# Causal attention of a two-layer decoder: four score products in one burst instead of two pairs

## The chip, the cores and the metric

The kernel runs on one core of a Trainium2 chip. A core has a matrix engine (TensorE, PE in the profile), a vector engine (VectorE, DVE), an activation engine (ScalarE, ACT), GpSimd (POOL) and SyncE (SP), which issues transfers. Each has its own queue of instructions and they meet only through semaphores. The metric is the device time of one execution in microseconds (us): the median of three runs before is 1012.23, from 1009.91 to 1012.77.

## The reference

Input are 16 sequences of 128 tokens with 128 features, and a context of the same size. Two layers follow each other, each with self attention, attention over the context and a mixture of eight experts. What matters here lies in layer 0: an attention over the context with 16 heads of width 8 (the cross half below), and behind it, inside the feed-forward part, a causal self attention with 16 heads of width 8:

```
q, k, v = split(layernorm(x) @ Wqkv + bqkv)                # 16 heads x 8
scores  = einsum('bqhd,bkhd->bhqk', q, k) / sqrt(8)
scores  = where(key <= query, scores, lowest number)
out     = einsum('bhqk,bkhd->bqhd', softmax(scores), v) @ Wo + bo
```

For one sequence the scores are 16 heads x 128 queries x 128 keys.

## The kernel before

Both narrow attentions are one software pipeline over 32 batches: sixteen sequences of the cross half (stage X0 in the code), then the same sixteen of the causal half (C0). An engine's program is a function `..._narrow` (PE's at L817, ACT's at L921, POOL's at L996, DVE's at L1053) with an `iteration(i)` that does one step of several batches: scores of batch i + 1, transposes, values and the way back of batch i, the output projection of batch i - 1, and the projections of batches i + 2 to i + 4. `paired` (L767) writes some iterations out and puts others into hardware loops: for the causal scores iterations 15 and 16 are written out, 17 to 26 are in a loop, 27 to 30 are written out. Nothing plans the order of the work: it is the order of the lines in each function, and the semaphores.

Heads are taken four at a time. POOL writes `wide` (L1041), which holds the keys of a head group masked so that one product of 32 contracted rows gives four heads' scores, 128 x 512 numbers in one PSUM bank. There are four such groups g, on rows 32g to 32g + 31 of `qT` and `wide`, and banks 0 to 3 take their results. For the causal half a second product onto the same bank, an identity times `future` in bf16, adds a very low number wherever the key lies behind the query (L837); I call it the mask. `scores(half)` (L823) issues groups 0 and 1 and their masks, then groups 2 and 3 and theirs, and each half raises `score_ps`.

DVE follows half by half in `soften` (L1062): the maximum `peak` (L1071), then `probs` = scores - peak (L1075), which raises `shifted`; that is what frees the two banks. Between the two halves and around them DVE's list has, in this order: the end of the softmax of batch i - 1 (`den` L1099, `merged` L1104), `normed` for batch i + 4 and the moments for batch i + 5 (L1080, L1084, L1087), `soften(0)`, `y` and its moments, `soften(1)`, the add to `y` (L1143). ACT takes exponentials (L932) and copies out of PSUM. PE goes on with `turn` (L857, transposes of the probabilities), L882 (values), L893 to L911 (transposes and projections) and L916 (transposes of the heads, on which `den` waits).

The semaphore `shifted` counts halves: before, half 0 of a batch waits for half 0 of the batch before it, half 1 for half 1.

Of the kernel before, what the change touches and what calls it, by code (L numbers as in the profile page):

```python
# [39 lines left out]
G = H // HG  # L40
# [32 lines left out]
def later(b, n):  # L73

    return not isinstance(b, int) or b >= n
# [36 lines left out]
def decoder(nc, a, out):  # L112
    with ExitStack() as ctx:
# [672 lines left out]
        def batch(i, s, only=None):  # L786

            if s is None:  # L790
                s, i = (X0, i) if i < NB else (C0, i - NB)
                if not 0 <= i < NB:
                    return None, None
            return (s, i) if only in (None, s) else (None, None)

        def since(s, b, n):

            return s is C0 or later(b, n)
# [18 lines left out]
        def pe_narrow(pe):  # L817
            after_previous(pe, X0.n)

            def iteration(i, par, within):  # L820
                p0, p1 = par, 1 - par

                def scores(half):  # L823
                    s, b = batch(i + 1, within)
                    if not s:
                        return
                    if half == 0:
                        pe.wait_ge(s["q"], b + 1 + s.past["q"])
                        pe.wait_ge(s["masked"], b + 1 + s.past["masked"])
                    if since(s, b, 1):  # L830
                        pe.wait_ge(s["shifted"], 2 * (b - 1) + half + 1 + s.past["shifted"])
                    for g in (2 * half, 2 * half + 1):
                        r = slice(32 * g, 32 * g + 32)
                        mm = nc.tensor.matmul(bank[:, g, :], qT[p1][r, :], wide[p1][r, 0:HG, :], start=True, stop=s.cross)  # L834
                    if not s.cross:
                        for g in (2 * half, 2 * half + 1):
                            mm = nc.tensor.matmul(bank[:, g, :], ident16[:, :], future[:, :, :], start=False, stop=True)  # L837
                    mm.then_inc(s["score_ps"], 1)

                def turn(g):  # L840
# [17 lines left out]
                    mm.then_inc(s["turn_ps"], 1)  # L858

                scores(0)  # L860
                scores(1)
                turn(0)
                turn(1)
                s, b = batch(i - 1, within)
# [7 lines left out]
                s, b = batch(i, within)  # L872
# [12 lines left out]
                s, b = batch(i + 4, within)  # L885
# [8 lines left out]
                s, b = batch(i - 1, within)  # L894
# [3 lines left out]
                s, b = batch(i + 2, within)  # L898
# [6 lines left out]
                s, b = batch(i + 3, within)  # L905
# [6 lines left out]
                s, b = batch(i, within)  # L912
# [1403 lines left out]
```

## Time and profile before

| what | value |
|---|---|
| median of three runs | 1012.23 us |
| the profiled execution | 1010.38 us |
| its span on the core | 1008.6 us |
| PE busy | 793.1 us, 79% |
| DVE busy | 662.6 us, 66% |
| ACT busy | 514.8 us, 51% |
| POOL busy | 420.4 us, 42% |
| L834, score products of both halves | 60.5 us |
| chain that ended last, share of PE | 56% |

The span is the time between the first and the last instruction on the core; the execution has 1.78 us around it. A busy share is an average over stages that differ; the causal half lies between 218 and 360 us of the span. In timelines each row is a start, a duration, and a number of instructions that run together as one piece; an f32 product is two instructions, so two products are "x4". Products overlap, so the start of the next piece says more than the end printed for this one. Windows give start and end, the length, the busy time and instructions of PE, PEld (weight loads), DVE, ACT and POOL in that order, the granted clock as a share of the full one, and the transfers. Brackets give how long the engine sat idle before, and which instruction released it.

### The profile page before, as it was taken

What the parts mean: (1) busy time and instruction counts of PE and PEld (TensorE: products, weight loads), DVE (VectorE), ACT (ScalarE), POOL (GpSimd) and SP (SyncE); (2) the same over time, 40 slices, a digit from 0 to 9 for tenths busy, and PEclk for the clock granted to TensorE, in tenths of its full rate; (3) what the DMA queues carried; (4) which work ended last, traced back from release to release, by engine and by line L of the source; (5) the groups of instructions that cost most, each with busy time, mean ns of one, the idle gap of its engine ahead of it and who ended that gap; (6) DMA issues with size and microseconds to landing.
All of it is one profiled execution on the core that took longest, in us unless ns stands there. A gap on an engine that the chain in (4) does not pass through costs nothing.

```text
span 1008.6 us, 20690 instructions
## 1 busy us (share of the span) xinstructions
PE 793.1 (79%) x6564; PEld 643.7 (64%) x6564; DVE 662.6 (66%) x1650; ACT 514.8 (51%) x1219; POOL 420.4 (42%) x535
## 2 busy tenths in 40 slices
PE   4656799999999984899477699999999972867730
PEld 3545466665555574788344589988988961766730
DVE  3865699998888747666377577567567667544434
ACT  2433588777777633455333365565665540433433
POOL 3241465663333112842367133332332330787743
PEclk9977699999999967999788999999999985899985
DMA  7500000000000010222111111100000010111141
GB/s 214 163 0 9 11 12 10 3 2 2 0 0 0 3 41 13 65 64 51 40 30 31 30 51 46 47 26 3 5 3 23 1 43 1 41 42 41 45 100 45
DMA packets 45681, 34.29 MB, mean 34 GB/s; under 512 B 5362, under 2 KB 40890, under 8 KB 45612
## 3 DMA queue, kind: packets, MB, share of 16 engines
q1 hardware_dynamic: 40268, 23.85, 8.1%
q0 software_dynamic: 4768, 9.32, 3.7%
q8 instruction: 36, 0.59, 0.3%
q10 hardware_dynamic: 576, 0.26, 0.1%
q14 instruction: 33, 0.27, 0.1%
HBM read 25.61 MB, written 8.26 MB: 34 GB/s over the span
## 4 chain that ended last, share of the span: by engine, by line
PE 56%; DVE 15%; issue 9%; POOL 7%; ACT 5%; DMA 5%; DVEq 1%; SPq 0%; POOLq 0%; ACTq 0%
PE bank L1462 6%; PE bank L1423 5%; PE bank L834 5%; PE bank L857 5%; PE bank L1796 4%; PE bank L882 3%; PE bank L1448 3%; DMA xb<-xn,row_from 3%; PE bank L1805 3%; PE bank L1479 3%; PE bank L1435 3%; POOL xb L1919 2%; PE bank L837 2%; POOL yo L1925 2%; DVE lane_hot L2091 2%
## 5 line engine op out<-in xcount | busy, mean ns | idle before, releaser
L1876 ACT ACTIVATE hidden<-bank,wring 128x128 f32<-128x128 f32 x312 | 89.2, 369 | 145.2 <-PE bank L1796 145.2
L1581 POOL TENSOR_TENSOR probs<-probs,den 128x512 f32<-128x512 f32 x64 | 65.9, 1042 | 161.0 <-DVE den L1618 161.0
L1919 POOL DMA_INDIRECT xb<-xn,row_from x78 | 82.8, 1062 | 93.6 <-DVE row_from L2099 56.0
L2117 DVE COPY wring<-wall 128x1156 f32 x78 | 65.9, 844 | 59.7 <-DVE ys L2134 53.5
L1796 PE MATMUL bank<-xT,wring 128*128 128x128 f32 x624 | 91.1, 291 | 6.5 <-DVE xT L2124 4.0
L940 ACT ACTIVATE probsT<-bank 128x512 f32<-128x512 f32 x128 | 69.7, 595 | 49.5 <-PE bank L857 48.3
L1796 PEld LDWEIGHTS bank<-xT,wring 128*128 128x128 f32 x624 | 79.7, 200 | 14.1 <-DVE xT L2124 10.3
L1805 PE MATMUL bank<-wring,hidden 128*128 128x128 f32 x624 | 83.9, 278 | 0.7 <-ACT hidden L1876 0.7
L1071 DVE TENSOR_REDUCE peak<-bank 128x8 f32<-128x1024 f32 x64 | 77.8, 1215 | 7.8 <-PE bank L834 4.7
L1075 DVE TENSOR_TENSOR probs<-bank,peak 128x1024 f32<-128x1024 f32 x64 | 78.3, 1224 | 5.7
L857 PE MATMUL bank<-ident,probs 128*128 128x128 f32 x512 | 70.0, 280 | 10.6 <-ACT probsT L940 7.1
L857 PEld LDWEIGHTS bank<-ident,probs 128*128 128x128 f32 x512 | 56.7, 142 | 33.7 <-issue 12.0
L1805 PEld LDWEIGHTS bank<-wring,hidden 128*128 128x128 f32 x624 | 77.4, 195 | 1.1 <-ACT hidden L1876 1.1
L1616 DVE TENSOR_REDUCE den<-probs 128x4 f32<-128x512 f32 x64 | 43.2, 674 | 47.1 <-ACT probs L1506 47.1
L932 ACT ACTIVATE probs<-probs 128x1024 f32<-128x1024 f32 x64 | 68.0, 1063 | 5.6 <-DVE probs L1075 5.6
L1462 PE MATMUL bank<-bothT,x_m 128*128 128x128 f32 x512 | 64.2, 285 | 0.7 <-ACT bothT L1551 0.7
L1462 PEld LDWEIGHTS bank<-bothT,x_m 128*128 128x128 f32 x512 | 61.0, 196 | 3.7 <-issue 2.4
L834 PE MATMUL bank<-wide,qT 32*128 32x512 f32 x256 | 60.5, 670 | 0.4 <-DVE probs L1075 0.2
L1423 PEld LDWEIGHTS bank<-bothT,wide 128*128 128x128 f32 x512 | 59.6, 192 | 1.4
L1603 DVE TENSOR_REDUCE peak<-bank 128x4 f32<-128x512 f32 x64 | 43.7, 684 | 25.0 <-PE bank L1423 25.0
L1423 PE MATMUL bank<-bothT,wide 128*128 128x128 f32 x512 | 59.7, 275 | 0.0
L1506 ACT ACTIVATE probs<-probs 128x512 f32<-128x512 f32 x64 | 40.0, 626 | 29.7 <-DVE probs L1607 29.7
(323 smaller groups left out, 1797.7 us busy)
## 6 DMA issues: line engine op xcount, KB each, us to landing
wall<-in_L_ffn_fc_w SPq DMA_DIRECT2D x16, 256.0 KB, 5.3
wall<-in_L_ffn_W SPq DMA_DIRECT2D x16, 256.0 KB, 3.1
yo<-ys SPq DMA_DIRECT2D x39, 64.0 KB
ctx_rows<-in_ctx SPq DMA_DIRECT2D x32, 64.0 KB, 1.8
xn<-m_normed SPq DMA_DIRECT2D x8, 256.0 KB, 2.3
xb<-xn,row_from POOLq DMA_INDIRECT x78, 2.6
y<-yo SPq DMA_DIRECT2D x4, 256.0 KB
tokensT<-yo SPq DMA_DIRECT2D x4, 256.0 KB
```

The costliest lines, as they stand in the source:

```text
L834: mm = nc.tensor.matmul(bank[:, g, :], qT[p1][r, :], wide[p1][r, 0:HG, :], start=True, stop=s.cross)
L857: mm = nc.tensor.transpose(quarters(4 + g % 2)[:, j, :], probs[p0][:, HG * g + j, :], ident[:, :])
L932: nc.scalar.activation(pr, pr, ACT.Exp, scale=s.scale).then_inc(s["probs"], 1)
L940: nc.scalar.activation(probsT[:, HG * g:HG * g + HG, :], quarters(4 + g % 2), ACT.Copy).then_inc(s["probsT"], 1)
L1071: nc.vector.tensor_reduce(peak[p1][:, hs], pair, AX.X, ALU.max).then_inc(s["chain"], 1)
L1075: nc.vector.tensor_tensor(probs[p1][:, hs, :], pair, peak[p1][:, hs].unsqueeze(2).to_broadcast([P, 2 * HG, P]), ALU.subtract).then_inc(s[" ...
L1423: mm = nc.tensor.matmul(quarters(g)[:, j, :], wide[p1][:, HG * g + j, :], bothT[p1][:, 1, :], start=True, stop=True)
L1462: mm = nc.tensor.matmul(quarters(4 + g % 2)[:, j, :], x1_m[:, HG * g + j, :], bothT[p0][:, 0, :], start=True, stop=True)
L1796: mm = nc.tensor.matmul(quarters(j % 2)[:, f, :], wring[:, j % WR, f * P:(f + 1) * P], xT[:, j % TR, :], start=True, stop=True)
L1805: mm = nc.tensor.matmul(bank[:, 6 + j % 2, 0:P], hidden[:, j % HR, f, :], wring[:, j % WR, FF + f * P:FF + (f + 1) * P], start=f == 0, sto ...
L1876: ins = nc.scalar.activation(hidden[:, j % HR, f, :], quarters(j % 2)[:, f, :], ACT.Gelu, bias=wring[:, j % WR, 2 * FF + P + f:2 * FF + P ...
L1919: nc.gpsimd.indirect_dma_start(xb[:, j % XR, :], None, xn[s.layer], bass.IndirectOffsetOnAxis(ap=row_from[:, j:j + 1], axis=0)).then_inc(s ...
```

## The change

In the causal half all four score products are issued in the first call of `scores`, followed by the masks of groups 0 and 1; the second call issues only the masks of groups 2 and 3. As the products of groups 2 and 3 now come with the first call, that call waits for both halves of the batch before (`2 * b`), and the second call waits for nothing. The cross half keeps its code.

```diff
@@ -827,9 +827,15 @@
                     if half == 0:
                         pe.wait_ge(s["q"], b + 1 + s.past["q"])
                         pe.wait_ge(s["masked"], b + 1 + s.past["masked"])
-                    if since(s, b, 1):
-                        pe.wait_ge(s["shifted"], 2 * (b - 1) + half + 1 + s.past["shifted"])
-                    for g in (2 * half, 2 * half + 1):
+                    if s.cross:
+                        if since(s, b, 1):
+                            pe.wait_ge(s["shifted"], 2 * (b - 1) + half + 1 + s.past["shifted"])
+                        groups = (2 * half, 2 * half + 1)
+                    else:
+                        if half == 0:
+                            pe.wait_ge(s["shifted"], 2 * b + s.past["shifted"])
+                        groups = range(G) if half == 0 else ()
+                    for g in groups:
                         r = slice(32 * g, 32 * g + 32)
                         mm = nc.tensor.matmul(bank[:, g, :], qT[p1][r, :], wide[p1][r, 0:HG, :], start=True, stop=s.cross)
                     if not s.cross:
```

The new code is six lines longer, so L834 becomes L840, L837 becomes L843 and L857 becomes L863. On PE, at the first written-out round of the causal half (`wide` and `qT` are the operands of a score product, `future` and `ident` those of a mask, `probs` is what the transposes take), the order before was:

```order
L916 MATMUL bank<-ident,headsT 128x128 x3
L834 MATMUL bank<-wide,qT 128x512 [waits narrow_shifted,narrow_masked,narrow_q]
L834 MATMUL bank<-wide,qT 128x512
L837 MATMUL bank<-future,ident 128x512 x2
L834 MATMUL bank<-wide,qT 128x512 [waits narrow_shifted]
L834 MATMUL bank<-wide,qT 128x512
L837 MATMUL bank<-future,ident 128x512 x2
L857 MATMUL bank<-ident,probs 128x128 [waits narrow_both,narrow_clean]
```

And in the changed kernel PE has at the same place:

```order
L922 MATMUL bank<-ident,headsT 128x128 x3
L840 MATMUL bank<-wide,qT 128x512 [waits narrow_shifted,narrow_masked,narrow_q]
L840 MATMUL bank<-wide,qT 128x512 x3
L843 MATMUL bank<-future,ident 128x512 x4
L863 MATMUL bank<-ident,probs 128x128 [waits narrow_both,narrow_clean]
```

The second pair of products has moved ahead of the first masks, and its wait is gone; the one wait for `shifted` that is left asks for both halves. In the hardware loop PE computes the semaphores' values as it goes; before, the start of a causal round in it was:

```order
L831 ISA [waits narrow_masked,narrow_q]
L834 MATMUL bank<-wide,qT 128x512 [waits narrow_shifted]
L834 MATMUL bank<-wide,qT 128x512
L837 MATMUL bank<-future,ident 128x512 x2
L831 REGISTER_ALU
L834 MATMUL bank<-wide,qT 128x512 [waits narrow_shifted]
L834 MATMUL bank<-wide,qT 128x512
L837 MATMUL bank<-future,ident 128x512 x2
```

Now it is:

```order
L836 ISA [waits narrow_masked,narrow_q]
L840 MATMUL bank<-wide,qT 128x512 [waits narrow_shifted]
L840 MATMUL bank<-wide,qT 128x512 x3
L843 MATMUL bank<-future,ident 128x512 x4
L851 ISA
L861 REGISTER_ALU [waits narrow_probs]
```

One register instruction between the pairs has gone, and one has moved behind the masks. The other engines' instructions stand in the order in which they stood.

## Rows read from the trace of the kernel before

**Rows 1.** Windows, S to S, rounds 16, 17-26, 27-29: length, busy, PEclk, DMA, GB/s.

```profile
227.07:235.37 8.30, 8.07 (x76) 4.93 (x75) 7.49 (x16) 5.86 (x13) 3.04 (x6) 1.00 0.02 4
235.37:318.59 83.22, 81.23 (x741) 49.13 (x741) 71.66 (x130) 58.53 (x121) 30.39 (x60) 1.00 0.00 0
318.59:343.49 24.90, 23.84 (x218) 14.21 (x217) 18.41 (x27) 17.56 (x37) 3.95 (x5) 1.00 0.01 2
```

**Rows 2.** Chain of waits, round 26: start us, length us, what.

```profile
310.42 1.06 PE bank L834 x4
311.48 0.54 PE bank L837 x2
```

**Rows 3.** Timeline of PE, round 15: start us, us, engine, line, operation, operands.

```profile
218.77 1.13 PE L834 MATMUL bank<-wide,qT 32*128 32x512 f32 x4
219.83 0.60 PE L837 MATMUL bank<-future,ident 128*128 128x512 bf16 x2
...
221.42 0.61 PE L837 MATMUL bank<-future,ident 128*128 128x512 bf16 x2
221.87 1.04 PE L857 MATMUL bank<-ident,probs 128*128 128x128 f32 x8
```

**Rows 4.** Timeline of PE in the cross half: four products together, then a pair.

```profile
155.19 1.16 PE L834 MATMUL bank<-wide,qT 32*128 32x512 f32 x8
156.28 1.09 PE L857 MATMUL bank<-ident,probs 128*128 128x128 f32 x8
...
197.59 1.13 PE L834 MATMUL bank<-wide,qT 32*128 32x512 f32 x4 [0.20 <-DVE probs L1075]
198.65 1.09 PE L857 MATMUL bank<-ident,probs 128*128 128x128 f32 x8
```

**Rows 5.** Timeline of DVE, from round 25's first peak to round 26's.

```profile
303.76 1.23 DVE L1071 TENSOR_REDUCE peak<-bank 128x8 f32<-128x1024 f32 x1
...
308.64 1.22 DVE L1075 TENSOR_TENSOR probs<-bank,peak 128x1024 f32<-128x1024 f32 x1
...
310.46 0.26 DVE L1099 RECIPROCAL den<-bank 128x16 f32<-128x16 f32 x1 [0.40 <-PE bank L916]
...
311.05 0.65 DVE L1080 TENSOR_SCALAR normed<-y,moments,rstd 128x128 f32 x1
...
312.17 1.23 DVE L1071 TENSOR_REDUCE peak<-bank 128x8 f32<-128x1024 f32 x1
```

**Rows 6.** Timeline of DVE, rounds 14 to 16.

```profile
218.61 1.22 DVE L1075 TENSOR_TENSOR probs<-bank,peak 128x1024 f32<-128x1024 f32 x1
...
220.64 0.34 DVE L1080 TENSOR_SCALAR normed<-y,moments,rstd 128x128 f32<-128x128 f32 x1
...
221.43 1.19 DVE L1071 TENSOR_REDUCE peak<-bank 128x8 f32<-128x1024 f32 x1
...
226.04 1.22 DVE L1075 TENSOR_TENSOR probs<-bank,peak 128x1024 f32<-128x1024 f32 x1
...
229.10 1.19 DVE L1071 TENSOR_REDUCE peak<-bank 128x8 f32<-128x1024 f32 x1
```

**Rows 7.** Timeline of DVE: the shift that released the pair of rows 4.

```profile
196.31 1.22 DVE L1075 TENSOR_TENSOR probs<-bank,peak 128x1024 f32<-128x1024 f32 x1
```

**Rows 8.** Timeline, round 25: its first product, and POOL's wide at its end.

```profile
302.04 1.13 PE L834 MATMUL bank<-wide,qT 32*128 32x512 f32 x4
...
310.58 1.04 POOL L1041 TENSOR_TENSOR wide<-kT,slot_of 128x512 f32<-128x512 f32 x1 [2.14 <-ACT kT L969]
```

**Rows 9.** Timeline of DVE, round 27.

```profile
320.29 1.23 DVE L1071 TENSOR_REDUCE peak<-bank 128x8 f32<-128x1024 f32 x1 [0.35 <-PE bank L837]
...
323.94 1.22 DVE L1075 TENSOR_TENSOR probs<-bank,peak 128x1024 f32<-128x1024 f32 x1
```

**Rows 10.** Timeline of DVE, round 30.

```profile
348.84 1.22 DVE L1075 TENSOR_TENSOR probs<-bank,peak 128x1024 f32<-128x1024 f32 x1
...
350.65 0.29 DVE L1143 TENSOR_TENSOR y<-bank,y 128x128 f32<-128x128 f32 x1 [0.59 <-PE bank L897]
```

## The prediction

> **What bounds the kernel now.** I read the windows of the causal stage first, then the chain of waits, then the timelines of TensorE (PE) and VectorE (DVE) for single rounds. A round is one iteration of the pipe; S is the start of its first score product. Causal scores are computed in rounds 15 to 30; 17 to 26 run in a hardware loop, the others are written out. The reader is to see in the windows that ten loop rounds take 83.22 us, 8.32 each, that PE is busy 81.23 us of them and DVE 71.66 us, and that the granted clock is 1.00 all along [rows 1]. In the chain the score products and masks of a round are themselves links: 1.06 us for a pair of products, 0.54 for its two masks, both twice [rows 2]. DVE waits for PE: den sat idle 0.40 us for TensorE's transposes [rows 5]. So PE sets the round, but DVE has little left: 7.17 us of busy time in 8.32, and gaps between dependent instructions on top. What DVE needs for a round decides how much of a saving on PE arrives.
>
> **What the change takes from PE.** Before, S to the first transpose of probabilities is 221.87 - 218.77 = 3.10 us [rows 3]. The masked-key products contract over 32 rows, one head group per 32-row strip of the array. The cross half of the same pipe shows both arrangements with the same shapes: a pair alone took 198.65 - 197.59 = 1.06 us to the next instruction, all four together 156.28 - 155.19 = 1.09 [rows 4]. So the third and fourth product cost 0.03 us if they stand directly behind the first two. Masks: two take 221.87 - 221.42 = 0.45 us up to the transposes, so four cost 0.90, and 0.99 if the second two cost the 0.54 that a pair has as a link of the chain [rows 2, 3]. New: 1.09 + 0.90 = 1.99, which is 1.11 less (1.02 by the other end). PE alone needs 8.30 us a round in the written-out rounds (8.30 in the first window, 24.90 for three in the last [rows 1]); it would then need 7.19. Everything behind the scores on PE (transposes, values, projections) keeps its order and moves forward by that amount within the round.
>
> **What the change adds: a wait at the head.** The first pair of products needed only the first half of the previous batch shifted by DVE; now it needs both halves. Queued behind this wait on PE are the four masks and all transposes of the round; DVE's next peak waits for them in turn. No product can now run beside DVE's last shift, so a loop closes: last shift ends, PE computes scores, DVE takes the peak, and so on to its last shift. Its parts:
> - shift to PE: a product held by a shift began at 197.59, the shift ended at 196.31 + 1.22 = 197.53, so 0.06 us [rows 4, 7]
> - S to the first peak: 320.29 - 318.59 = 1.70 in round 27, where DVE had sat waiting for the masks [rows 1, 9]; 0.03 more for the burst, and I take 1.75
> - first peak to end of last shift in a loop round: 308.64 - 303.76 + 1.22 = 6.10 [rows 5]
>
> Together 7.91 us. DVE's own list, peak to peak, is 312.17 - 303.76 = 8.41 less the 0.40 of waiting: 8.01 [rows 5]. But that contains a normed of 0.65 us where 0.34 is seen with GpSimd (POOL) out of the way [rows 5, 6]; with the short one it is 7.70.
>
> Which of the two normed costs will it be? In the round that began with S = 302.04, POOL's wide ran from 310.58 to 311.62, over the start of normed at 311.05 [rows 5, 8]. It waits for kT, which comes behind PE's projections, and so began 8.54 us behind S. With PE's 1.11 gone it begins at S + 7.43 and ends at S + 8.47; normed begins at S + 1.75 + (311.05 - 303.76 - 0.40) = S + 8.64. It misses wide by 0.17 us and should be short. The bounds of the round are therefore 7.70 (DVE's list short and the loop somewhat less than sized) and 8.01 (normed still held), and I take the loop, 7.91, which lies between.
>
> The Trainium skill, SBUF — State Buffer, section Who interferes with whom, says of exactly this pair that VectorE and GpSimd share one port pair as an exclusive lock: whoever begins first holds it for its whole instruction, and the other stands still. The trace agrees: normed ended 0.08 us behind wide. By that rule a wide still running would hold normed to its end, a round of up to 8.01 and 1003.2 us; finished before, it would cost nothing and leave the sum below as it is.
>
> **The sum**, round by round.
> - Round 15 starts late. S was 218.77 while the previous shift (218.61 + 1.22) ended at 219.83 [rows 3, 6]: PE really ran beside it. Now S is 219.89, 1.12 later. The peak comes at 219.89 + 1.75 = 221.64, against 221.43.
> - DVE needs 226.04 - 221.43 + 1.22 = 5.83 from this peak to the end of its last shift [rows 6], so round 16 has S = 227.53 against 227.07; PE would be ready at 219.89 + 7.19 = 227.08. Its peak is at 229.28 (229.10 before) and round 17 starts at 229.28 + 5.83 + 0.06 = 235.17 against 235.37: 0.20 gained.
> - Ten loop rounds of 7.91: S of round 27 is 314.27 against 318.59, 4.32 gained.
> - Rounds 27 to 29 have no statistics for later batches on DVE. Peak to end of the last shift is 323.94 - 320.29 + 1.22 = 4.87 [rows 9], so the loop is 6.68, below PE's 7.19: the full 1.11 each, 3.33.
> - Round 30 ends in DVE's add to y, which came 350.65 - 343.49 = 7.16 behind S. TensorE's part comes 1.11 earlier, but the last shift ended at 348.84 + 1.22 = 350.06, 6.57 behind S [rows 1, 10]; with 0.05 more for the burst 0.54 is gained, and DVE is late next.
>
> Together 4.32 + 3.33 + 0.54 = 8.19 us. The profiled execution took 1010.38 us (a span of 1008.6 and 1.78 around it), which is 1.85 below the median of 1012.23. The sum gives 1002.2 on its own run and 1004.0 from the median; I forecast 1003.0, between them. DVE, ACT and POOL lose and gain no instruction. ACT's exponentials and copies keep their order; they now start earlier behind a round's S, and ACT, with 58.53 us busy in 83.22, covers that [rows 1]. A wait that ACT newly runs into would cost its own length per round.
>
> **Rivals.**
> - DVE holds the round where it is: with register work and waits that the sum misses, a loop round stays near 8.32. Then 0.20 + 3.33 + 0.54 = 4.07 are left: 1006.3, or 1008.2 from the median. For it: both of DVE's bounds are within 0.6 us of the present round. Against it: den still waited for PE [rows 5], so DVE was not yet the bound. Chance 0.14.
> - PE's saving arrives whole, because DVE can do with 7.19: 16 x 1.11 - 1.12 for the late start is 16.6, so 993.8. Against it: that would be DVE almost without a gap. Chance 0.05.
> - The stage ends earlier but what follows does not, or the gain is lost in other waits: 1010 to 1012. Against it: what follows works on the rows of y that DVE's add completes [rows 10]. Chance 0.07.
> - Slower: four strips do not overlap behind the masks as they do in the cross half, and the burst takes two pairs' time, 2.12. The same loop then has 8.94 a round: 6.2 lost in ten rounds, about 1.9 at the head, nothing gained at the end, some 1018 to 1019. It decides from a loop round of 8.32 + 4.07/10 = 8.73, a burst of 1.91. For it: the serial loop between PE and DVE is new. Against it: the 1.09 of the same four products [rows 4]. Chance 0.04.
>
> **How the numbers follow.** My forecast has 0.70 and spans 7.70 to 8.01 a round, 1000.1 to 1003.2 on the profiled run and up to 1005 from the median. Adding most of the first rival and half a microsecond for the end gives 999.5 to 1007.5. About 0.3%, 3 us, is what a measurement of this kernel can tell from no change. Faster by more: 0.70 + 0.14 + 0.05 = 0.89; within: 0.07; slower: 0.04.
>
> **What would show it.** In the changed profile the eight passes of a causal round's products should stand together in about 1.1 us and four masks behind them; PE should sit idle ahead of them, released by DVE's shift (L1075's counterpart), some 0.7 us in each loop round; den should no longer wait for PE; loop rounds should be 7.9 us and rounds 27 to 29 7.2. Wrong would be a burst over 1.3 us, no idle time on PE ahead of the burst, normed still over 0.5 us together with loop rounds over 8.1, or a new wait of ACT inside the round.

## The result, and the profile after

The changed kernel took 997.06 us (median of five runs, 996.53 to 999.18), where the kernel before took 1012.23. Compared run against run the ratio is 0.9862, interval 0.9846 to 0.9878: about 14 us less. The forecast was 1003.0 with 999.5 as its lower end, so the kernel became faster, as forecast, and by more than the forecast's range allows. The profiled execution after took 997.06 us with a span of 995.3.

I read the changed stage first. Windows of the profile after, S to S, for rounds 17 to 26 and 27 to 29 (length, then busy time and instructions of PE, PEld, DVE, ACT, POOL, granted clock, transfers), against [rows 1]:

```profile
233.53:312.43 78.90, 68.54 (x731) 47.11 (x741) 69.67 (x132) 59.13 (x122) 30.55 (x61) 1.00 0.00 0
312.43:333.87 21.44, 19.90 (x214) 13.59 (x217) 17.30 (x26) 16.71 (x33) 3.29 (x5) 1.00 0.01 2
```

Ten loop rounds take 7.89 us each, where they took 8.32 and the forecast said 7.91; the three behind them take 7.15 each, against 8.30 before and 7.19 forecast. PE is busy 68.54 us of the 78.90, DVE now 69.67: PE has idle time that it did not have. Where it sits is seen in PE's timeline, first in round 15 (to be held against [rows 3]), then in loop round 25:

```profile
218.15 1.14 PE L840 MATMUL bank<-wide,qT 32*128 32x512 f32 x8 [1.14 <-DVE probs L1081]
219.45 0.81 PE L843 MATMUL bank<-future,ident 128*128 128x512 bf16 x3 [0.16 <-issue]
220.10 1.04 PE L863 MATMUL bank<-ident,probs 128*128 128x128 f32 x8
...
304.45 1.14 PE L840 MATMUL bank<-wide,qT 32*128 32x512 f32 x8 [0.65 <-DVE probs L1081]
305.75 0.81 PE L843 MATMUL bank<-future,ident 128*128 128x512 bf16 x3 [0.16 <-issue]
```

The eight passes stand in one piece of 1.14 us, and the transposes begin 220.10 - 218.15 = 1.95 behind the burst's start, where they began 3.10 behind it. Three masks are listed of four, but the loads of their weights in the same round are four:

```profile
219.22 0.55 PEld L843 LDWEIGHTS bank<-future,ident 128*128 128x128 bf16 x4 [0.76 <-issue]
```

In the whole stage there are 64 loads beside 48 products. So the record of each round's first mask is missing, which makes PE's 68.54 us above some 2 us too low, and the idle 0.16 ahead of the masks is no real gap: the three take 220.10 - 219.45 = 0.65, 0.22 each, which puts the first of four some 1.08 behind the burst's start, where the forecast had 1.09.

PE sits idle 0.65 us ahead of the loop round's burst until DVE's shift. DVE's and POOL's rows of the same round, against [rows 5] and [rows 8]:

```profile
303.17 1.23 DVE L1081 TENSOR_TENSOR probs<-bank,peak 128x1024 f32<-128x1024 f32 x1
...
304.51 0.25 DVE L1105 RECIPROCAL den<-bank 128x16 f32<-128x16 f32 x1
...
305.09 0.41 DVE L1086 TENSOR_SCALAR normed<-y,moments,rstd 128x128 f32 x1
...
306.17 1.23 DVE L1077 TENSOR_REDUCE peak<-bank 128x8 f32<-128x1024 f32 x1
...
311.05 1.23 DVE L1081 TENSOR_TENSOR probs<-bank,peak 128x1024 f32<-128x1024 f32 x1
```

```profile
303.97 1.04 POOL L1047 TENSOR_TENSOR wide<-kT,slot_of 128x512 f32<-128x512 f32 x1 [0.99 <-ACT kT L975]
```

The loop of the forecast can be read off: the shift ends at 303.17 + 1.23 = 304.40, the burst starts 0.05 later, the peak 1.72 behind that, and the round's last shift ends 311.05 + 1.23 - 306.17 = 6.11 behind the peak; together 7.88. `den` has lost its wait for PE. `wide` ends at 305.01, just ahead of `normed` at 305.09, which is short (0.41, where it was held to 0.65).

DVE's last shift of the cross half, the rows that end round 30, against [rows 10], with S at 333.87, and the last add to `y` of the stage:

```profile
216.78 1.23 DVE L1081 TENSOR_TENSOR probs<-bank,peak 128x1024 f32<-128x1024 f32 x1
...
339.23 1.22 DVE L1081 TENSOR_TENSOR probs<-bank,peak 128x1024 f32<-128x1024 f32 x1
340.37 0.28 DVE L1149 TENSOR_TENSOR y<-bank,y 128x128 f32<-128x128 f32 x1
...
351.22 0.29 DVE L1149 TENSOR_TENSOR y<-bank,y 128x128 f32<-128x128 f32 x1 [1.58 <-PE bank L903]
```

Before, that last add was:

```profile
361.65 0.29 DVE L1143 TENSOR_TENSOR y<-bank,y 128x128 f32<-128x128 f32 x1 [1.73 <-PE bank L897]
```

So the stage did what was forecast. Counted from the cross half's last shift (218.61 before, 216.78 after), round 30's add to `y` came 132.04 us later before and 123.59 later after: 8.45 gained, 8.19 forecast. The profiled executions differ by 13.3 us. Of the rest, 1.83 lies ahead of that shift, in unchanged code. The other 3 lie behind the stage, where neither forecast nor [rows 1] looked. Windows of PE there (length, busy time and instructions of PE, granted clock, share and GB/s of transfers), before:

```profile
350.94:356.60 5.66, 4.23 (x55) 1.00 0.16 46
356.60:361.60 5.00, 2.00 (x8) 0.77 0.20 56
361.60:364.60 3.00, 2.62 (x13) 0.50 0.23 67
...
376.60:379.60 3.00, 3.00 (x15) 0.50 0.00 0
379.60:382.60 3.00, 2.75 (x35) 0.98 0.03 5
```

and after:

```profile
345.20:348.20 3.00, 1.86 (x30) 1.00 0.03 5
348.20:351.20 3.00, 1.12 (x3) 0.87 0.31 87
351.20:354.20 3.00, 2.64 (x13) 0.50 0.24 69
...
357.20:360.20 3.00, 3.00 (x16) 0.50 0.27 79
360.20:363.20 3.00, 2.91 (x25) 0.93 0.00 0
```

In the pipe's last batches PE waits most of the time (2.00 busy in 5.00 us, 1.12 in 3.00), and the granted clock falls to half, the 1.2 GHz level (at about 359.3 before and 350.4 after, by the shares in these rows). The next stage, the routing to the experts, begins with dense PE work, and that work runs at half clock: until about 379.7 before, until about 360.6 after. PE's timeline there, before:

```profile
362.00 2.82 PE L1729 MATMUL bank<-ident,m_normed 128*128 128x128 f32 x12 [0.38 <-DVE y L1143]
364.61 3.42 PE L1738 MATMUL bank<-gate_w,tokensT 128*128 128x8 f32 x16
...
370.48 3.42 PE L1738 MATMUL bank<-gate_w,tokensT 128*128 128x8 f32 x16
373.75 6.31 PE L1751 MATMUL bank<-ident,wall 128*128 128x128 f32 x28
379.90 0.22 PE L1766 MATMUL bank<-both,before 128*128 128x136 bf16 x1
```

and after (the same lines, six later):

```profile
351.56 2.82 PE L1735 MATMUL bank<-ident,m_normed 128*128 128x128 f32 x12 [0.39 <-DVE y L1149]
354.18 3.42 PE L1744 MATMUL bank<-gate_w,tokensT 128*128 128x8 f32 x16
...
360.05 2.14 PE L1744 MATMUL bank<-gate_w,tokensT 128*128 128x8 f32 x16
...
366.54 0.22 PE L1772 MATMUL bank<-both,before 128*128 128x136 bf16 x1
```

I call the time from the first L1729 to L1766 the gate work. The first pieces cost the same, the second set of gate logits (L1738 before, L1744 after) 2.14 instead of 3.42. The gate work took 17.90 us before and 14.98 after. Nothing in its code was changed.

### The profile page after: what moved, and what is told of

It reads as the page before. It is cut to its first block, busy times and chain, and to the rows that moved or that the text cites. A ratio compares the mean times of both kernels' runs of the same rounds, so it can differ in the third digit from the quotient of the medians.

```text
span 995.3 us, 20684 instructions
## 1 busy us (share of the span) xinstructions
PE 769.0 (77%) x6548; PEld 636.3 (64%) x6564; DVE 662.1 (67%) x1650; ACT 514.3 (52%) x1219; POOL 419.7 (42%) x535
## 4 chain that ended last, share of the span: by engine, by line
PE 46%; DVE 23%; issue 11%; POOL 8%; ACT 5%; DMA 5%; DVEq 1%; SPq 0%; POOLq 0%; ACTq 0%
PE bank L1468 6%; PE bank L1429 5%; DVE peak L1077 4%; PE bank L1802 4%; PE bank L1454 3%; PE bank L1811 3%; PE bank L1485 3%; DMA xb<-xn,row_from 3%; PE bank L840 3%; PE bank L1441 3%; DVE probs L1081 2%; PE bank L863 2%; POOL xb L1925 2%; PE bank L888 2%; DVE lane_hot L2097 2%
## 5 line engine op out<-in xcount | busy, mean ns | idle before, releaser
L2123 DVE COPY wring<-wall 128x1156 f32 x78 | 69.1, 886 | 59.6 <-DVE ys L2140 53.4
L863 PEld LDWEIGHTS bank<-ident,probs 128*128 128x128 f32 x512 | 56.5, 142 | 33.7 <-issue 12.2
L863 PE MATMUL bank<-ident,probs 128*128 128x128 f32 x512 | 69.7, 280 | 10.7 <-ACT probsT L946 6.7
L1026 POOL TENSOR_SCALAR_AFFINE_SELECT probs<-probs 128x1024 f32<-128x1024 f32 x32 | 35.0, 1093 | 36.9 <-ACT probs L938 34.8
```

What stands on the lines that cost most here:

```text
L863: mm = nc.tensor.transpose(quarters(4 + g % 2)[:, j, :], probs[p0][:, HG * g + j, :], ident[:, :])
L2123: V.tensor_copy(wring[:, j % WR, :], wall[:, bass.ds(e * WCOL, WCOL)]).then_inc(s["copied"], 1)
```

## The experiments

For each profile I give two lengths: the stage, from the start of the cross half's last shift (in unchanged code) to the last add to `y` (L1143), which takes in the two iterations behind round 30, and the gate work. The last column is not of the profile alone: it is the granted clock over the whole span, the median of all runs of that kernel (for before, of the 57 runs that stood beside the experiments).

| kernel | median us | ratio to before (95%) | stage us | gate work us | clock, all runs |
|---|---|---|---|---|---|
| before | 1012.23 | 1 | 143.0 | 17.9 | 0.907 |
| before_again | 1009.96 | 1.000 (0.9986 to 1.0014) | 143.0 | 17.9 | 0.909 |
| wait_only | 1007.26 | 0.9976 (0.9955 to 0.9996) | 143.8 | 12.5 | 0.9125 |
| before_delay | 1010.6 | 1.0003 (0.9987 to 1.002) | 143.5 | 12.6 | 0.909 |
| before_warm | 1002.58 | 0.993 (0.9915 to 0.9944) | 142.6 | 12.5 | 0.916 |
| after | 997.06 | 0.9862 (0.9846 to 0.9878) | 134.4 | 15.0 | 0.912 |
| after_again | 997.9 | 0.9864 (0.9836 to 0.9892) | 134.3 | 12.9 | 0.912 |
| order_only | 997.02 | 0.9864 (0.9841 to 0.9887) | 133.7 | 12.5 | 0.911 |
| after_delay | 1003.79 | 0.9949 (0.9929 to 0.9968) | 136.2 | 17.8 | 0.9055 |
| after_warm | 997.18 | 0.9876 (0.9859 to 0.9893) | 134.1 | 11.6 | 0.9145 |
| masks_first | 997.31 | 0.9868 (0.9847 to 0.9888) | 131.6 | 15.8 | 0.909 |
| masks_first_warm | 993.95 | 0.9841 (0.9827 to 0.9855) | 131.3 | 11.6 | 0.914 |

Each ratio is against runs of before on the same chip beside it; for the experiments their medians were 1009.49 to 1010.39.

**before_again: the kernel before, unchanged.** Does the half-clock stretch repeat?

> The kernel before once more, unchanged, to see what moves by itself. Between the two profiles the changed stage itself (first product of round 15 to the last add to y of the causal half) became 8.6 us shorter; 1.8 us more lie ahead of it and about 3 us behind it, where TensorE's granted clock was at half for 20.7 us in the profile of before and for about 9.6 us in that of the changed kernel. Theory A (the change is worth the 8 to 9 us of its stage, the rest comes and goes between executions): this profile differs from the first in at least one of the two places, by over 1 us (round 15 not starting at 218.8, or a stretch at half clock far from 20.7 us). Theory B (the rest belongs to the change as well): round 15 starts at 218.8 within 0.3 us and the half-clock stretch behind the causal half is again 19 to 22 us. Time by both: 1010 to 1013.

The stage and the gate work repeat within 0.1 us. (The 8.6 us of this expectation are counted from the cross half's last shift, as in the table.) What lies ahead of that shift came out 2.0 us shorter with no edit at all; over all twelve profiles it varies from 216.6 to 222.6. So the 1.83 us ahead of the stage are within the scatter of unchanged code.

**after_again: the changed kernel once more.**

> The changed kernel once more, unchanged. Theory A: its stage repeats within 0.3 us (loop rounds of 7.88 us), but the start of round 15 (218.15) or the stretch at half clock behind the stage (9.6 us) differs by over 1 us from the first profile. Theory B: both repeat within 0.3 and 1.5 us. Time by both: 996 to 1000.

The stage repeats (134.3); the gate work was 2.0 us shorter still, with more of it at full clock.

**wait_only: the merged wait, products in the old order.** (A diff of this section shows the main lines of its edit; "..." stands for lines left out.)

```diff
-                    if since(s, b, 1):
-                        pe.wait_ge(s["shifted"], 2 * (b - 1) + half + 1 + s.past["shifted"])
+                    if s.cross:
+                        if since(s, b, 1):
+                            pe.wait_ge(s["shifted"], 2 * (b - 1) + half + 1 + s.past["shifted"])
+                    elif half == 0:
+                        pe.wait_ge(s["shifted"], 2 * b + s.past["shifted"])
```

> The merged wait alone: the order of before (pair, masks, pair, masks), but the first pair waits for both halves of the previous batch. Theory of the prediction: round 15 starts 1.1 us later because the last shift of the cross half holds it; all later rounds stay bound by TensorE at 8.30 to 8.32, since the loop through VectorE (1.70 + 6.10 + 0.06 = 7.86) is shorter. So 1.1 us slower than before, 1012 to 1014. Rival (the loop through VectorE is what sets the round once the wait is merged): loop rounds near 7.9 here too, and the time falls as with the change, 1000 to 1004.

Its loop rounds are as before, 312.28 - 303.96 = 8.32, but round 15 starts late. Its rows, DVE's last shift of the cross half and then PE:

```profile
219.29 1.22 DVE L1078 TENSOR_TENSOR probs<-bank,peak 128x1024 f32<-128x1024 f32 x1
220.66 1.13 PE L837 MATMUL bank<-wide,qT 32*128 32x512 f32 x4 [1.14 <-DVE probs L1078]
...
237.26 1.13 PE L837 MATMUL bank<-wide,qT 32*128 32x512 f32 x4
...
303.96 1.13 PE L837 MATMUL bank<-wide,qT 32*128 32x512 f32 x4
...
312.28 1.13 PE L837 MATMUL bank<-wide,qT 32*128 32x512 f32 x4
```

S of round 15 is 220.66 - 219.29 = 1.37 behind the shift's start, where it was 0.16 before [rows 3, 6], and round 17 is still 17.97 behind it against 16.76: the wait alone costs 1.21 us at the head, as expected, and shortens no round. The stage came out only 0.8 us longer, as its last batches were 0.45 shorter. Yet the kernel became 2.4 us faster by its ratio (interval 0.9955 to 0.9996), with a gate work of 12.5. That missed the expectation of 1012 to 1014, and was the first sign that more than the stage's length decides what comes behind.

**order_only: the new order, with the two waits kept apart.**

```diff
-                    if since(s, b, 1):
-                        pe.wait_ge(s["shifted"], 2 * (b - 1) + half + 1 + s.past["shifted"])
-                    for g in (2 * half, 2 * half + 1):
...
+                    for pair in ((half,) if s.cross else (0, 1) if half == 0 else ()):
+                        if since(s, b, 1):
+                            pe.wait_ge(s["shifted"], 2 * (b - 1) + pair + 1 + s.past["shifted"])
+                        for g in (2 * pair, 2 * pair + 1):
...
```

> The new order alone: all four products ahead of the four masks, but the second pair keeps its own wait, so that the first pair may run beside VectorE's last shift. Theory of the prediction: the second pair is released by the last shift as in the changed kernel, takes 1.06 us instead of the burst's 1.09, and nothing else differs: loop rounds of 7.85 to 7.9, the time of the changed kernel within 1 us, 996 to 999. Rival (that the four run as one burst is what saves TensorE's time): a pair released alone cannot overlap with the first, TensorE has 1 us less per round saved and the time lies half way, 1002 to 1007.

It runs as the changed kernel does (0.9864), with a stage of 133.7. So the order of the products carries the gain in the stage; the merged wait adds none and costs 0.7 us at the head, as round 17 starts 16.04 us behind the shift here and 16.75 in the changed kernel. PE's products of two loop rounds and of round 29:

```profile
301.36 1.82 PE L835 MATMUL bank<-wide,qT 32*128 32x512 f32 x8
...
309.21 1.83 PE L835 MATMUL bank<-wide,qT 32*128 32x512 f32 x8
...
332.05 1.14 PE L835 MATMUL bank<-wide,qT 32*128 32x512 f32 x8
```

In the loop rounds the first pair runs beside the shift, the second waits for it, and the eight passes spread over 1.83 us; the round is still 309.21 - 301.36 = 7.85, as DVE closes it and PE has the time. In round 29, where nothing holds the second pair, they stand in 1.14.

**before_warm: full-array products of no use to the result, in PE's idle time of the pipe's last two batches.**

```diff
                 if s:
+                    if not s.cross and isinstance(b, int) and b >= NB - 2:
+                        for n in range(4 if b == NB - 2 else 9):
+                            nc.tensor.matmul(bank[:, 0, :], ident16[:, :], future[:, :, :], start=True, stop=True)
                     pe.wait_ge(s["merged"], b + 1 + s.past["merged"])
```

> The kernel before, with mask products of no use (bf16, 128x512, into bank 0, which nobody reads any more) in TensorE's two last waits for merged: four in the iteration behind the last scores, nine in the one after; they end before the wait does. Theory C (the granted clock makes the part that the prediction missed): behind the causal half the clock does not fall or is at half for under 8 us instead of 20.5, the way from the last add to y to the first lane_hot of the expert routing falls from 23.8 to 18.5 us or less, and the kernel is 4 to 6 us faster than before, 1003.5 to 1006. Rival (the clock falls whatever stands in these waits, and what the change gains behind its stage has another cause): 23.8 us again, the time of before within 1 us.

The stage is 142.6, 0.45 shorter in its last batches, and the clock stays at full through the first gate work. PE's timeline and windows:

```profile
357.85 1.89 PE L868 MATMUL bank<-future,ident 128*128 128x512 bf16 x8
...
361.70 1.68 PE L1732 MATMUL bank<-ident,m_normed 128*128 128x128 f32 x12 [0.38 <-DVE y L1146]
363.28 1.95 PE L1741 MATMUL bank<-gate_w,tokensT 128*128 128x8 f32 x16
```

```profile
358.00:361.00 3.00, 2.24 (x10) 1.00 0.31 87
361.00:364.00 3.00, 2.62 (x21) 1.00 0.13 37
...
367.00:370.00 3.00, 2.92 (x25) 0.92 0.31 87
```

The same twelve transposes cost 1.68 instead of 2.82, the logits 1.95 instead of 3.42, the gate work 12.5 instead of 17.9; and the kernel took 7.1 us less by its ratio, its median a little below what was expected. More PE work made it faster: this shows that the half clock behind the stage costs the kernel before several us, and that they can be won without any change of the rounds.

**after_warm: the same products in the changed kernel.**

> The changed kernel with the same useless products in the same two waits. Theory C: the way to lane_hot is 18.5 us or less, which is 0.5 to 2.5 us faster than the changed kernel, and against the other kernel with the useless products only the gain of the stage itself remains, 8.0 to 9.5 us: 994.5 to 997. Rival: nothing moves, 997 to 998, and the distance to the other kernel stays 13 to 14 us.

The gate work fell to 11.6, yet the total did not fall (0.9876 against 0.9862 and 0.9864). From before_warm to after_warm the medians lie 5.4 us apart, where the stage differs by 8.5 and the gate work by 0.9; the time is the rival's, the distance is neither's. What came behind the routing (from the first `lane_hot`, L2091, to the end) was 2.4 us longer in after_warm's profile than in before_warm's; over the twelve profiles it varies from 621.8 to 625.8. So the two gains do not simply add up in this pair, and why they do not stays open.

**after_delay and before_delay: useless products of some 1.6 and 1.0 us ahead of round 29's scores**, to move the stage's end. In the changed kernel:

```diff
+                    if half == 0 and isinstance(i, int) and i == 2 * NB - 3:
+                        for n in range(15):
+                            nc.tensor.matmul(bank[:, 0, 0:2 * P], ident16[:, :], future[:, 0:2, :], start=True, stop=True)
                     for g in groups:
```

In the kernel before the same, with 9 in place of 15.

> The changed kernel with fifteen of these useless products at the same place, 1.6 us. Theory D: the clock falls again 2.5 to 3 us ahead of the next stage's first transposes and stays at half for about 20 us; the way to lane_hot grows from 18.8 to 20.9 us to 23.8, and the delay costs 4 to 6.5 us, 1001.5 to 1004. Rival: it costs its own 1.6 us, 999 to 1000.

> The kernel before with nine useless bf16 mask products (128x256, 0.11 us each) ahead of the score products of round 29, into bank 0, which is free there: TensorE is the bound of that round, so the stage ends 1.0 us later. In both profiles of before the clock fell 2.5 to 2.75 us ahead of the next stage's first transposes and stayed at half for 20.5 us; with the merged wait alone it fell at those transposes and stayed for 3.4 us. Theory D (where in the work the clock falls repeats from execution to execution and moves with the length of the stage, so that any shift of about 1 us removes the long stretch): round 29 costs 1.0 us more, the way from the last add to y to lane_hot falls from 23.8 to 18.4, and the delay makes the kernel 3 to 5 us faster, 1005.5 to 1007.5. Rival (the short stretches come from what the change does in the rounds, the length of the stage is no matter): 23.8 us again and a kernel that is 1 us slower, 1010.5 to 1012.

after_delay lost 0.0085 to 0.0087 of before's time, some 8.7 us, by its ratio, for a stage only 1.8 us longer. Its gate work took 17.8, as in the kernel before, and the windows show the clock at half from about 351 to 371:

```profile
350.00:353.00 3.00, 0.80 (x2) 0.66 0.31 87
353.00:356.00 3.00, 2.62 (x12) 0.50 0.08 22
...
368.00:371.00 3.00, 3.00 (x16) 0.50 0.00 0
371.00:374.00 3.00, 2.75 (x34) 0.93 0.02 5
```

That is before_warm's answer from the other side. before_delay missed its expectation: its profiled execution took 1003.82 us with a gate work of 12.6, as the theory had it, but most of its twelve runs lay at 1009 to 1012, and the ratio is 1.0003. The granted clock of whole runs shows that this profile was not typical: 0.917 in it, the highest of the twelve, and 0.909 in the median run, near the 0.907 of the kernel before. Which point of the stage's end brings the long stretch and which the short is not settled.

**masks_first: in each round, the first two masks ahead of the burst, in PE's idle time.**

```diff
...
+                    elif half == 0:
+                        pe.wait_ge(s["shifted"], 2 * (b - 1) + 1 + s.past["shifted"])
+                        for g in (0, 1):
+                            nc.tensor.matmul(bank[:, g, :], ident16[:, :], future[:, :, :], start=True, stop=False)
+                        pe.wait_ge(s["shifted"], 2 * b + s.past["shifted"])
+                        for g in range(G):
+                            r = slice(32 * g, 32 * g + 32)
+                            mm = nc.tensor.matmul(bank[:, g, :], qT[p1][r, :], wide[p1][r, 0:HG, :], start=g >= 2, stop=g < 2)
...
```

> The changed kernel, with the masks of groups 0 and 1 ahead of the products, in the idle time in which TensorE waits for VectorE's last shift (they need the first half only); then the four products, then the masks of groups 2 and 3. VectorE's first peak follows the burst at once. Theory of the prediction (loop rounds are held by shift, burst, two masks, peak): the two masks leave the loop, which becomes 7.35 us, and VectorE's own list of 7.70 to 7.75 takes over: ten loop rounds 1.3 to 1.8 us shorter, written-out rounds up to 0.1 us longer for one more change between masks and products; 995.5 to 997. Rival (VectorE's own list already holds 7.88): loop rounds stay at 7.85 to 7.9, and the time at 997 to 998.

```profile
301.77 0.38 PE L839 MATMUL bank<-future,ident 128*128 128x512 bf16 x1
302.70 1.14 PE L843 MATMUL bank<-wide,qT 32*128 32x512 f32 x8 [0.55 <-DVE probs L1084]
303.78 0.60 PE L846 MATMUL bank<-future,ident 128*128 128x512 bf16 x2
...
310.35 1.14 PE L843 MATMUL bank<-wide,qT 32*128 32x512 f32 x8 [0.49 <-DVE probs L1084]
```

(Of the two masks ahead one is listed.) This loop round is 310.35 - 302.70 = 7.65; ten of them take 77.20, 7.72 each, near the 7.70 to 7.75 expected of DVE's own list. The stage is 2.8 us shorter than with the change. The profiled execution took 993.84, but the median, 997.31, is just outside the expected 995.5 to 997: the clock of the runs is 0.909, below the changed kernel's 0.912.

**masks_first_warm: this with the products of before_warm.**

> Both of these together. Theory C and the loop: 993 to 995.5, the fastest so far. Rivals as above: 997 to 998.

993.95 us (993.67 to 994.75), ratio 0.9841: a stage of 131.3 and a gate work of 11.6 together. It has the lowest median of the study; by the ratios it lies 2 to 3 us below masks_first and the changed kernel, with intervals that overlap.

**The totals together.** As the clock has two levels, the clock column gives the time at half clock in a span: 187 us in the kernel before, 175 in the changed one. Its price can be read from wait_only: the gate work there ran at 0.87 of the full clock, 3.3 us of it at half, where before all 17.9 did, and took 5.4 us less, so 0.37 us for each us at half. The difference of the stages plus this price, an estimate, comes within 2 us of the measured ratio for every kernel but after_warm, where it gives 2.7 us too much. So, after_warm apart, the totals follow the stage and the clock together, and neither alone.

## Why the prediction was right and wrong

- *The burst costs 1.09 and PE saves 1.11 a round.* Right: S to the transposes is 1.95 (3.10 before), 1.15 less; rounds 27 to 29 are 1.15 shorter. order_only shows that the order does it without the merged wait.
- *A loop closes at 7.91 us.* Right, and by its parts: 0.05 + 1.72 + 6.11 = 7.88. The idle PE ahead of the burst, the short `normed`, the vanished wait of `den` are all there.
- *0.20 gained at rounds 15 and 16.* Between the two profiles nothing was gained there: round 17 starts 16.76 us behind the cross half's last shift before, 16.75 after. The rest of the sum made up for it: 4.32 in the ten loop rounds (4.12 forecast without that 0.20), 3.46 (forecast 3.33) in the next three, 0.66 (0.54) in round 30.
- *Rival: PE's saving arrives whole, 993.8.* Wrong as a mechanism, although the measured time lies between it and the forecast: loop rounds are 7.88 and not 7.19. *DVE holds the round at 8.32* and *four strips do not overlap* are excluded by the same rows; *what follows does not move up* by the stage's 8.45 arriving in the total.
- *The sum.* This is the step that failed. It ended with the stage's 8.19 us and took all that follows as moved and not changed; the lower end, 999.5, left it half a microsecond. The clock was 1.00 in the windows of [rows 1], and I read on from that as if it held where the stage ends. Behind it the gate work at half clock took 17.9 us before and 12.5 to 15.0 in after, after_again, order_only and wait_only: 2.9 to 5.4 us less, and 2.0 apart between two profiles of the same kernel. In the two profiles at hand this term is 2.9; with the stage's 143.0 - 134.4 = 8.6 and 1.8 of scatter ahead of it, it makes up the 13.3. By the ratio the gain is 14: 8.6 in the stage, and the clock of all runs, 0.912 against 0.907, prices 12 us less at half clock at another 4.4. That the clock behind the stage is worth several us is shown by before_warm and after_delay; how much of the changed kernel's own 14 us it made is an estimate, and after_warm does not follow it.

What makes the clock rise again is not shown. Before, PE was busy nearly all the time from 361.60 to 379.60 with transposes and gate logits at 0.50; after, the clock rose at 360.6 amid the same work.

## What to carry to other kernels

Here products on separate row strips overlapped only while nothing that uses the whole array stood between them (a pair took 1.06 us, four together 1.09, two pairs with masks between them 1.06 each), so issue them together; and when PE is relieved, add up the loop through the other engine to see how much arrives (here 0.43 us of 1.11 a round while DVE closed the loop, all of it where DVE had room). Read the granted clock behind the changed stage too: a stage that ends in short bursts on PE can hand the next one a slow clock, and moving its end can cost several us (8.7 for 1.6 in after_delay). Before timing small changes, consider filling such a gap with useless products, which gave the kernel before 7.1 us, the changed kernel nothing, and left the runs of masks_first_warm within 1.1 us of each other. And where two kernels' totals are compared, compare the granted clock of all their runs too: one profile can be untypical, as before_delay's was.

## What the runs showed that I had not expected

- Useless work paid: with thirteen products of 128x512 in bf16 the kernel before had a median of 1002.58 us, beside 1010.39 without. The twelve transposes behind them took 1.68 us at full clock and 2.82 at half.
- 1.6 us of useless work cost some 8.7 us in after_delay, whose gate work ran at half clock nearly throughout.
- A wait that held the stage back by 1.21 us (wait_only) came with a kernel that was 2.4 us faster, at a granted clock of 0.9125 over its runs against 0.907.
